# Attention and routed-expert block in one launch: where the low halves of the first key weights are made, and the order of work between keys, queries and values

## The edit

In the first stage (batch element 0) four things move. The low halves of the two first key weight parts are made by VectorE, between the first two low halves of the hidden rows, and no longer by GpSimd; TensorE waits for each of them at its own half of the first key unit. The fourth turn (`turn_normalised(KE + 1)`) stands in front of the first key unit and no longer between its halves. GpSimd cuts the query weights first, then makes two key units' low halves, then those of the value weights, then the other two key units', and ScalarE makes the value weights' high halves after key unit 1 and no longer after unit 3. On VectorE the first query unit is read before the last key unit's low half is made, and the second query unit's low half comes behind the second value unit. For batch element 1 the order stays.

```diff
--- before.py
+++ after.py
@@ -660,15 +660,14 @@
                 pool.wait_ge(ht_mm[b], NC * KE)
                 pool.memset(acc[:, b * NT:(b + 1) * NT, :], 0.0).then_inc(acc_zero, 1)
 
-            def keys_lo():
-
-                for u in range(KEYS_POOL):
+            def keys_lo(units):
+
+                for u in units:
                     c, g = divmod(u, G)
                     part = slice(c * CH, (c + 1) * CH)
                     pool.wait_ge(kv_hi, u + 1)
                     pool.tensor_tensor(k_lo[:, g, part], raw_of(0, u), k_hi[:, g, part].bitcast(F32),
                                        ALU.subtract).then_inc(k_cut, 1)
-                inverse_deviations(0, NT, NC + 1)
 
             def values_lo(b):
 
@@ -871,11 +870,11 @@
             for b in range(B):
                 n0 = b * HEADS
                 if b == 0:
-                    pool.wait_ge(xn_set, NT)
-                    cut_wkv(0, (0,))
                     cut_wq(n0, 0)
-                    keys_lo()
+                    keys_lo(range(2))
                     cut_wkv(0, (1,))
+                    keys_lo(range(2, KEYS_POOL))
+                    inverse_deviations(0, NT, NC + 1)
                 else:
                     cut_wkv(b, (0, 1))
                     cut_wq(n0, 0)
@@ -1240,24 +1239,23 @@
                     if very_last and q >= NS - 2:
                         turn_slot(q - (NS - 2))
 
-            def keys(b, u, halves=range(KE)):
+            def keys(b, u):
 
                 c, g = divmod(u, G)
-                if u == 0:
-                    pe.wait_ge(wkv_lo_set, 4 * b + halves[-1] + 1)
                 if b > 0 and u in (0, 2):
                     pe.wait_ge(exp_set, NT * b * HEADS - 1 + u // 2)
                 if u >= 4:
                     pe.wait_ge(kv_raw, 16 * b + u - 3)
                 tokens = slice(c * CH, (c + 1) * CH)
-                for k in halves:
+                for k in range(KE):
+                    if u == 0:
+                        pe.wait_ge(wkv_lo_set, 4 * b + (k if b == 0 else 1) + 1)
                     if g == 0:
                         pe.wait_ge(ht_hi[b], KE * c + k + 1)
                     last = moving_late(kv_bank(u), (wk_hi[:, k, g, :], wk_lo[:, k, g, :]),
                                        (h_hi[b][:, k, tokens], h_lo[b][:, k, tokens]), k == 0, k == KE - 1,
                                        (ht_lo[b], KE * c + k + 1) if g == 0 else None)
-                if KE - 1 in halves:
-                    last.then_inc(kv_mm, 1)
+                last.then_inc(kv_mm, 1)
 
             def values(b, j):
 
@@ -1282,10 +1280,8 @@
 
 
                 if b == 0:
-                    keys(0, 0, (0,))
                     turn_normalised(KE + 1)
-                    keys(0, 0, (1,))
-                    for u in range(1, G * NC):
+                    for u in range(G * NC):
                         keys(0, u)
                         if u == 4:
                             modulate(1)
@@ -1686,7 +1682,7 @@
                 if b == 0:
                     for u in range(G * NC):
                         upper(0, u)
-                        if u + 1 == KEYS_POOL:
+                        if u == 1:
                             cut_weights(0, 1)
                         if u >= 6:
                             normalise_second((u - 6) * 2)
@@ -1827,8 +1823,12 @@
                 nc.vector.tensor_tensor(h_lo[0][:, k, part], raw[:, u % 2, :], h_hi[0][:, k, part].bitcast(F32),
                                         ALU.subtract).then_inc(ht_lo[0], 1)
 
-            for u in range(KE):
-                first_hidden_lo(u)
+            first_hidden_lo(0)
+            for k in range(KE):
+                dve.wait_ge(wkv_hi_set, k + 1)
+                nc.vector.tensor_tensor(wk_lo[:, k, :, :], wkv_raw[:, k, :, 0, :], wk_hi[:, k, :, :].bitcast(F32),
+                                        ALU.subtract).then_inc(wkv_lo_set, 1)
+            first_hidden_lo(1)
             dve.wait_ge(rows_t, 1)
             nc.vector.tensor_copy(qk_bias[:, :], ps_o[:, 0:HEADS + G])
             nc.vector.tensor_copy(gate_t[:, :, :].rearrange("p k e -> p (k e)"),
@@ -2170,21 +2170,23 @@
 
                         if u > KEYS_POOL:
                             keys_lo(0, u - 1)
+                    dve.wait_ge(vb_set, 16)
+                    queries_raw(n0, 0, b, 0, 0, after=(ht_lo[0], NC * KE))
                     keys_lo(0, nk - 1)
-                    dve.wait_ge(vb_set, 16)
+                    queries_lo(n0, 0, 0)
+                    kv_raw_part(b, nk)
+                    queries_raw(n0, 0, b, 1, 0, after=(ht_lo[0], NC * KE), bank=ps_o)
+                    kv_raw_part(b, nk + 1)
+                    queries_lo(n0, 0, 1)
                 else:
                     output_lo(n0 - 1, 1)
-
-                raw_free = (ht_lo[0], NC * KE) if b == 0 else (k_cut, nk * (b + 1))
-                queries_raw(n0, 0, b, 0, 0, after=raw_free)
-                queries_lo(n0, 0, 0)
-                kv_raw_part(b, nk)
-                queries_raw(n0, 0, b, 1, 0, after=raw_free, bank=ps_o)
-                if b > 0:
+                    queries_raw(n0, 0, b, 0, 0, after=(k_cut, nk * (b + 1)))
+                    queries_lo(n0, 0, 0)
+                    kv_raw_part(b, nk)
+                    queries_raw(n0, 0, b, 1, 0, after=(k_cut, nk * (b + 1)), bank=ps_o)
                     add_projection(n0 - 1, 1, b - 1, 1, 0)
-                queries_lo(n0, 0, 1)
-                kv_raw_part(b, nk + 1)
-                if b > 0:
+                    queries_lo(n0, 0, 1)
+                    kv_raw_part(b, nk + 1)
                     add_projection(n0 - 1, 1, b - 1, 1, 1)
                 kv_raw_part(b, nk + 2)
                 for i in range(NT):
```

## The computation

```python
mod = (silu(c) @ wmod).reshape(2, 6, 1, 256)
sa, ca, ga, sb, cb, gb = (mod[:, i] for i in range(6))
ga = sign(ga) * max(abs(ga), 0.25)          # gb likewise
h = layernorm(x) * (1 + ca) + sa
q = (h @ wq + bq) + pe                      # 16 heads of 128
k, v = split(h @ wkv + bkv); k = k + pe     # 4 groups of 128 each
probs = softmax(causal(q @ k.T / sqrt(128)))
x = x + ga * ((probs @ v) @ wo)
h = layernorm(x) * (1 + cb) + sb
gates = softmax(top_2(h @ gate_w.T))
x = x + gb * sum_over_2(gates * (h @ expert_w[e].T + expert_b[e]))
```

## Baseline

| | |
|---|---|
| time, median of 3 runs | 886.15 us (886.14 to 887.43) |
| time of the profiled execution | 888.38 us |
| its span | 886.6 us |
| TensorE matmul (PE) busy | 865.9 us, 98% of the span |
| VectorE (DVE) busy | 744.0 us, 84% |
| ScalarE (ACT) busy | 542.8 us, 61% |
| GpSimd (POOL) busy | 330.2 us, 37% |
| chain that ended last, by engine | PE 89%, DVE 5%, POOL 2%, ACT 1% |

### One profiled run, no edit

The page is one execution under the profiler, slowest core; times in us unless marked ns, Lnnn a source line. Parts: engine busy times, 40 slices in busy tenths (PEclk is TensorE's granted clock), DMA queues, the critical chain, the costliest instruction groups (busy, mean ns, idle before and its releaser), DMA issues.

```text
span 886.6 us, 17025 instructions
## 1 busy us (share of the span) xinstructions
PE 865.9 (98%) x5433; PEld 772.0 (87%) x5433; DVE 744.0 (84%) x1684; ACT 542.8 (61%) x1249; POOL 330.2 (37%) x400
## 2 busy tenths in 40 slices
PE   8999999999999999999999999999999999999995
PEld 7788888888888888888888989999898888889994
DVE  6877888888888888878878888888888989888777
ACT  4687666666666666664566666666666666665462
POOL 3654122222222222131434444444422223587465
PEclk9999999999999999999999999999999999999998
DMA  7000710000000000200000000000000000442493
GB/s 268 1 12 14 248 50 13 13 12 12 12 12 12 12 12 12 100 15 6 1 26 13 14 13 13 13 13 13 13 13 13 11 9 11 146 164 75 146 288 114
DMA packets 37203, 43.35 MB, mean 49 GB/s; under 512 B 3105, under 2 KB 34367, under 8 KB 37055
## 3 DMA queue, kind: packets, MB, share of 16 engines
q1 hardware_dynamic: 34776, 36.20, 12.7%
q0 software_dynamic: 2304, 6.29, 2.3%
q10 hardware_dynamic: 56, 0.02, 0.0%
HBM read 32.28 MB, written 15.20 MB: 54 GB/s over the span
## 4 chain that ended last, share of the span: by engine, by line
PE 89%; DVE 5%; POOL 2%; ACT 1%; issue 1%; DMA 1%; POOLq 0%; SPq 0%; DVEq 0%; ACTq 0%
PE ps_t L1093 14%; PE ps_s L977 8%; PE ps_s L981 8%; PE ps_s L978 8%; PE ps_o L969 7%; PE ps_o L973 7%; PE ps_o L970 7%; PE ps_m L977 4%; PE ps_m L981 4%; PE ps_m L978 4%; PE ps_m L969 3%; PE ps_m L973 3%; PE ps_m L970 3%; PE ps_o L1103 1%; PE ps_t L977 1%
## 5 line engine op out<-in xcount | busy, mean ns | idle before, releaser
L1451 ACT ACTIVATE pt_hi<-ps_t 128x512 fp32r<-128x512 f32 (+2 forms) x320 | 171.0, 534 | 124.9 <-PE ps_t L1093 124.2
L1501 ACT ACTIVATE probs<-ps_s,neg_max 128x128 f32<-128x128 f32 (+7 forms) x256 | 190.1, 742 | 79.7 <-DVE neg_max L1890 76.9
L1899 DVE TENSOR_TENSOR pt_lo<-ps_t,pt_hi 128x512 fp32r<-128x512 f32 (+2 forms) x320 | 192.6, 602 | 12.8 <-ACT pt_hi L1451 9.0
L1890 DVE TENSOR_REDUCE neg_max<-ps_s 128x1 f32<-128x128 f32 (+7 forms) x256 | 192.6, 752 | 3.7
L725 POOL TENSOR_TENSOR q_lo<-raw,q_hi 128x512 fp32r<-128x512 f32 x60 | 77.3, 1289 | 310.5 <-ACT q_hi L1451 310.5
L1093 PE MATMUL ps_t<-ident,probs 128*128 128x128 f32 x1152 | 188.6, 272 | 0.9 <-DVE pt_lo L1899 0.9
L1093 PEld LDWEIGHTS ps_t<-ident,probs 128*128 128x128 f32 x1152 | 141.9, 141 | 20.9 <-DVE pt_lo L1899 4.9
L977 PE MATMUL ps_s<-k_hi,q_hi 128*128 128x512 f32 (+2 forms) x354 | 148.6, 420 | 2.4 <-ACT probs L1501 2.4
L1937 DVE SCALAR_TENSOR_TENSOR acc<-ps_m,rsum,acc 128x256 f32<-128x256 f32 x256 | 111.5, 477 | 16.4 <-PE ps_m L981 15.7
L1884 DVE TENSOR_TENSOR ps_s<-ps_s,mask 128x128 f32<-128x128 f32 x256 | 75.7, 296 | 57.2 <-PE ps_s L981 49.6
L981 PE MATMUL ps_s<-k_hi,q_lo 128*128 128x512 f32 (+2 forms) x354 | 123.4, 349 | 0.0
(11 more groups left out here) (340 smaller groups left out, 1725.2 us busy)
## 6 DMA issues: line engine op xcount, KB each, us to landing
slot_out_dram<-y_slot SPq DMA_DIRECT2D x38, 128.0 KB, 2.8
wq_raw<-in_L_attn_wq_dram SPq DMA_DIRECT2D x32, 128.0 KB, 2.4
wo_raw<-in_L_attn_wo_dram SPq DMA_DIRECT2D x32, 128.0 KB, 2.0
wkv_raw<-in_L_attn_wkv_dram SPq DMA_DIRECT2D x2, 1024.0 KB, 6.4
acc<-in_L_attn_x_dram SPq DMA_DIRECT2D x2, 1024.0 KB, 17.0
we_raw<-in_L_ffn_expert_w_dram SPq DMA_DIRECT2D x1, 2048.0 KB, 8.6
slot_rows<-slot_rows_dram SPq DMA_DIRECT2D x2, 1024.0 KB, 8.5
slot_rows_dram<-in_L_attn_x_dram SPq DMA_DIRECT2D x1, 1920.0 KB, 16.9
```

The costliest lines, as they stand in the source:

```text
L1451: return nc.scalar.activation(dst, src, ACT.Copy, scale=scale)
L1501: nc.scalar.activation(probs[par][:, prob_offset(i):prob_offset(i) + w], ps_s[:, i % 2, col:col + w], ACT.Exp, bias=neg_max[:, par, i:i + ...
L1890: nc.vector.tensor_reduce(neg_max[:, par, i:i + 1], ps_s[:, i % 2, col:col + w], AXIS_X, ALU.max, negate=True).then_inc(max_set, 1)
L1899: nc.vector.tensor_tensor(pt_lo[:, q % PT, lo:CH], ps_t[:, q % 2, lo:CH], pt_hi[:, q % PT, lo:CH].bitcast(F32), ALU.subtract).then_inc(pt_ ...
```

## A guess before measuring

TensorE, 98% busy, was taken to bound the kernel. Terms of 0.8 + 0.38 + 1.17 = 2.35 us at TensorE were booked as 2.1 us, so 886.15 - 2.1 = 884.0 us, range 882.5 to 885.7.

## Timing with the edit

Change in run time: -0.26%.

The changed kernel took 884.28 us (median of 22 runs, 883.75 to 886.77) against 886.18 us (median of 22 runs, 885.73 to 888.26). The ratio is 0.9974, 95% interval 0.9968 to 0.9981: 1.9 us by the medians, 2.3 us by the ratio. The times of each kernel fall into two groups, 1.7 to 1.9 us apart, and the third experiment bears on the reason: 10 of the 22 of before lie at 887.4 us and above, 4 of the 22 of after at 885.8 us and above. Between the medians of the lower groups alone (886.00 and 884.18 us) lie 1.8 us.

The account below looks back on a forecast made before the run.

Parts of the forecast that it names:

- TensorE bounds the kernel, and what is saved in the first stage reaches the end: First stage, before the head frames: TensorE is 98% busy, so a microsecond of its idle time saved reaches the end whole.
- 0.8 us for the earlier start of the keys: Start of the keys: TensorE's 0.81 us wait for the first wk_lo on GpSimd goes, taken as 0.8 us.
- The clock expected at its lower level again behind the gap: Behind the gap at the keys' start: granted clock 0.53 expected again, so no more gain booked.
- GpSimd's new order makes VectorE wait, and TensorE doesn't feel it: 18 to 32 us: VectorE keeps only 0.3 to 0.6 us of the 0.8, while TensorE, running ahead, keeps it.
- 0.38 us for the wait on the value weights' low halves: Values: TensorE's 0.38 us wait for wv_lo goes.
- 1.17 us for the wait on the second value unit: Values: TensorE's 1.17 us wait goes, as VectorE writes that unit ahead of its q_hi wait and q_lo.
- A quarter of a microsecond lost in the chain of maxima and exponentials: First scores, maxima and exponentials over VectorE and ScalarE: chain moves up only some 1.8 us, so 2.1 booked, not 2.35.
- The route to 887.5 us: GpSimd's wv_lo delays the fourth key low half over 3 us, VectorE stalls; slower by over 0.2% given 0.07.

Follow-up runs that it names:

- the third experiment: The kernel before with six more 128x128 identity transposes on TensorE just ahead of the first key unit: 886.20 us, ratio 0.9995, none of 11 times in the upper group.

## Looking back

### Why the prediction was right, and where its terms were off

The main cause is VectorE's order of queries and values. In the kernel before, VectorE waited for ScalarE's high half of each query unit and then made its low half before it wrote out the value unit behind it, and TensorE stood 1.17 us for the second value unit's result. With the new order alone, and the rest of the kernel as before, the time was 884.59 us against 886.58 us beside it (ratio 0.9977, 0.9968 to 0.9986), 1.8 us by the lower groups of times; with the whole change it is 884.28 us against 886.18 us.

The change has three parts here: the first key weights' low halves made by VectorE, with the fourth turn ahead of the keys (the first); GpSimd's new order, which makes the value weights' low halves earlier (the second); and VectorE's new order (the third). The last key low half was moved with the third part and not tried alone.

Where the head frames begin in the span shows how the stages add up. These are the first transposes of the first head frame, in four kernels whose traces lack the stretch at half the clock (0.53 granted from 14.5 to 18 us) that the trace of before has: the kernel before with TensorE's gap filled by six transposes,

```profile
53.30 0.60 PE L1093 MATMUL ps_t<-ident,probs 128*128 128x128 f32 x4
```

the first part of the change alone,

```profile
52.46 0.60 PE L1091 MATMUL ps_t<-ident,probs 128*128 128x128 f32 x4
```

the second and third part alone,

```profile
51.58 0.60 PE L1093 MATMUL ps_t<-ident,probs 128*128 128x128 f32 x4
```

and the whole change.

```profile
50.82 0.60 PE L1092 MATMUL ps_t<-ident,probs 128*128 128x128 f32 x4
```

The first part moves the frames up by 0.84 us (0.76 on top of the others), the second and third by 1.72, all three by 2.48 us. These are single traces, in which the key weights landed up to 0.3 us apart. In the old kernel's own trace, with the half-clock stretch, the row is

```profile
55.16 0.60 PE L1093 MATMUL ps_t<-ident,probs 128*128 128x128 f32 x4
```

The first scores, and the stall behind them, with the old order (gap filled):

```profile
37.06 0.28 PE L977 MATMUL ps_s<-k_hi,q_hi 128*128 128x256 f32 x1
...
38.75 0.50 PE L977 MATMUL ps_t<-wv_hi,h_hi 128*128 128x512 f32 x1 [1.18 <-DVE key_raw L1862]
```

The first scores with the new order (second and third part), where TensorE has no such stall:

```profile
36.79 0.28 PE L977 MATMUL ps_s<-k_hi,q_hi 128*128 128x256 f32 x1
```

Point by point:

- **TensorE bounds the kernel, and what is saved in the first stage reaches the end.** Right. The 2.48 us at the first frame reach the last instruction: the spans of the two traced executions, the old kernel with the gap filled and the changed kernel, are 884.7 and 881.8 us, and the medians of the spans of their lower groups 884.5 and 881.95 us.
- **0.8 us for the earlier start of the keys.** Right within the span (0.84 and 0.76 us), mis-sized in the time. With the first part alone the kernel took 885.97 us, against 886.20 us for the kernel with the filled gap, which shares with it that no time lies in the upper group: 0.2 us. Against the old kernel beside it, 886.58 us with a third of its times in the upper group, it is 0.6 us. On top of the other two parts it brought 884.55 to 884.28 us, 0.3 us, between sets of runs in which the old kernel itself differs by 0.3 us. In the kernels in which GpSimd no longer makes the first key weights' low halves the device time stands 2.2 us over the span, in all others 1.75 us. With two tiny GpSimd instructions put back it stood 1.74 us over, but the span grew by 0.7 us and the time was 884.51 us. That the difference follows GpSimd's program is shown; by what path, and why the span grew when it was gone, stays open. In the trace of that kernel the key weights landed 0.78 us later in the span.
- **The clock expected at its lower level again behind the gap.** Missed for the traced execution: 1.00 was granted in 14.5 to 18 us where it had been 0.53. That this level is not fixed for a kernel was not foreseen at all. The two executions traced with the half-clock stretch (0.53 and 0.55) lie in the upper groups of their kernels' times, the six without it in the lower ones, and the head frames begin 1.9 us later with it (55.16 us in the old kernel, 53.30 with the gap filled). With six transposes in the gap ahead of the keys, none of 11 times of the old kernel lay in the upper group; in the three sets of runs of the kernel before 25 of 76 did. The changed kernel still had 4 of 22, at a mean clock of 0.992 for the whole execution; none of these was traced, and whether they have the same stretch is open. The Trainium skill, TensorE: Matmul & The Clock Gate, Part 1, says that the lower level is the default and activity releases it, and that the number of matmuls at the lower level at a kernel's start differs from run to run. The traces agree with the first in that the level fell behind a thinly used stretch and not where TensorE was kept busy. The two groups of times of one kernel are like the second, though the stretch here comes after 14.5 us and not at the start.
- **GpSimd's new order makes VectorE wait, and TensorE doesn't feel it.** Right. A wait of 1.81 us for GpSimd's fourth key low half is new, and TensorE was busy in 14.00 of 14 us from 18 to 32 us. VectorE starts the last key unit's raw result at 29.89 us, against 30.20 in the old kernel with the gap filled and 29.50 with the first part alone: it keeps 0.31 us, at the lower end of the 0.3 to 0.6 us forecast.
- **0.38 us for the wait on the value weights' low halves.** Wrong. It was there in one execution only. With GpSimd's order as before it was absent in three traces of other kernels: with the new VectorE order alone GpSimd ended the low halves (`wv_lo`) at 31.62 us and TensorE was ready at 32.59. Moving them forward changed the time from 884.59 to 884.55 us.
- **1.17 us for the wait on the second value unit.** Right in cause, too small. From the first score matmul to the first head frame the old order takes 16.24 us (37.06 to 53.30, with the gap filled) and the new one 14.79 (36.79 to 51.58, second and third part), 1.45 us less. The idle time listed with the gap filled, 1.18 us, is less than the stall costs, as the overlap with the matmul in front is lost as well (the one behind the stall is listed with 0.50 us and not 0.40). The first scores come 0.27 us earlier, which with the 1.45 makes the 1.72. A second, short stall had been there that the prediction did not book: the third value unit waited for the first one's result, which VectorE wrote after 0.76 us of waiting for ScalarE's high half of the first query unit (0.15 us of idle time are listed there with the first part alone).
- **A quarter of a microsecond lost in the chain of maxima and exponentials.** Wrong: nothing was lost there. TensorE's waits on exponentials were 1.2 us in total with the old order and with the new one.

So 884.0 us against 884.28 measured came from a sum in which one term (0.38) did not exist, one (0.8) shows at a third of its size in the time, and one (1.17) was worth 1.7. That the errors nearly cancel is luck; that VectorE's order sets TensorE's wait was foreseen. The route to 887.5 us, a delay of GpSimd's fourth key low half by over 3 us, did not open. It ended at 27.36 us in the changed kernel; it had ended at 28.08 us in the trace of the old one, but that trace has the half-clock stretch. Against the old kernel with the gap filled, where it ended at 25.32 us, it is 2.0 us late:

```profile
20.29 5.03 POOL L669 TENSOR_TENSOR k_lo<-key_raw,k_hi 128x512 fp32r<-128x512 f32 x4
```

with the gap filled, and changed

```profile
24.85 2.51 POOL L669 TENSOR_TENSOR k_lo<-key_raw,k_hi 128x512 fp32r<-128x512 f32 x2
```

So VectorE did stall behind it, but TensorE was far enough ahead not to feel 2.0 us.

### What to carry to other kernels

On an engine that runs in order, put the work that another engine waits for ahead of the work that must itself wait for a third: writing results before low halves that hung on ScalarE was worth 1.7 us here, and the earlier start of the keys, with two subtractions moved from GpSimd to VectorE, some 0.3 us of time. Before a wait is booked as a gain, look whether a second execution has it too: the 0.38 us for the value weights' low halves, and the half-clock stretch behind the first gap, came in some executions only. And check the device time against the span in each kernel that is compared: a move that is plain in the span can be half given back outside it.

### What the runs showed of the hardware

- TensorE's granted clock fell to its lower level (0.53 of full speed in 14.5 to 18 us) behind a stretch of 2.5 us in which it was busy 0.94 us, and stayed at the upper level where it was busy 2.09 us of the same stretch. The second and third part alone, busy only 1.04 us there, was traced at 1.00. So the fall came behind a thinly used stretch in some executions and not in others; the kernel before has 25 of 76 times in its upper group.
- A VectorE subtraction of 128x512 elements takes 0.69 us alone and up to 1.78 us beside GpSimd subtractions. A GpSimd subtraction of that size takes 1.25 to 1.3 us beside little of VectorE, and up to 1.83 us beside much of it.
- With two GpSimd instructions and their waits fewer near the start the device time stands 2.2 us over the span and not 1.75, in three kernels against five, with a spread of at most 0.13 us within each. Two tiny subtractions and the waits put back brought 1.74.
